# Last expert stage: the turned stream kept in SBUF and added at the end, six PSUM banks for the first products

### What is the reference?

```python
logits = jnp.einsum('bsd,de->bse', x, gate_w) + gate_b
probs = jax.nn.softmax(logits, axis=-1)
top_probs, top_idx = jax.lax.top_k(probs, 2)
top_probs = top_probs / jnp.sum(top_probs, axis=-1, keepdims=True)
dispatch = jnp.sum(jax.nn.one_hot(top_idx, n_experts) * top_probs[..., None], axis=-2)
h1 = jnp.einsum('bsd,edh->bseh', x, w1)
h2 = jnp.einsum('bsd,edh->bseh', x, w2)
hidden = jax.nn.silu(h1) * h2
expert_out = jnp.einsum('bseh,eho->bseo', hidden, w3)
return jnp.einsum('bseo,bse->bso', expert_out, dispatch)
...
t = t + _L3_ffn_ref(_ln_t(t), ...)
x = _from_tokens(t, x)
```

### Which lines change?

The turned stream is still put into banks 6 and 7 by matmuls, but ScalarE then copies both banks into SBUF (`stream_kept`, in the space of `f_both`), and VectorE adds it to the two finished sums at the very end, in place of one copy by ScalarE and one by VectorE. The sums begin with `start=True` at expert 0. So banks 6 and 7 are free at the start of the stage: the transposed gates and the spread gates of this stage lie there, and the six banks 0 to 5 serve as three pairs from piece 0 on. Three pieces instead of two come before the gates' transposes, with 3 idle products instead of 8 to fill the time; piece 3 comes ahead of the first spreads, pieces 4 and 5 between the two pairs of spreads, 6 and 7 behind them. VectorE multiplies the gates of chunks 0 and 1 behind piece 3 (before: behind piece 1), those of chunks 2 and 3 behind piece 5 (before: behind piece 3).

```diff
--- before.py
+++ after.py
@@ -332,17 +332,13 @@
             so_far = sum((f - 1) % 3 == slot for f in range(1, EXP2)) if which == 3 else 0
             return slot, so_far + (e - 1) // 3 + 1
 
-        def spread_bank(c):
-
-            return 4 + c % 2
+        def spread_bank(n, c):
+
+            return (4, 6)[n] + c % 2
 
         def pair_of(kk):
 
-            return kk % 2 if kk < CHUNKS else (kk - 4) % 3
-
-        def before_in_pair(kk):
-
-            return next((i for i in range(kk - 1, -1, -1) if pair_of(i) == pair_of(kk)), None)
+            return kk % 3
 
         def attention_steps(step):
 
@@ -484,7 +480,7 @@
                         sp.dma_start(gate_rows[slot][:, at], rows[e:e + 1, at].broadcast_to([P, TOK // 2])).then_inc(
                             S(f"gate_row{slot}_{half}"), 16)
             for half in range(2):
-                sp.wait_ge(S(("out_ready_act", "out_ready_vec")[half]), 1)
+                sp.wait_ge(S("out_ready"), half + 1)
                 s = slice(half * 512, (half + 1) * 512)
                 sp.dma_start(out[:, s], yfin[:, s]).then_inc(S("stored"), 16)
             sp.wait_ge(S("stored"), 32)
@@ -628,6 +624,10 @@
                            scale=1.0 / C).then_inc(S("ln_std"), 1)
             if table_after:
                 act.preload_act_table(table_after)
+            if n == 3:
+                act.wait_ge(S("stream_turned"), 1)
+                for half in range(2):
+                    act.activation(stream_kept(half), ps[:, 6 + half, :], ACT.Copy).then_inc(S("stream_kept"), 1)
             if n == 0:
                 for i in range(3):
                     token_high(act, i)
@@ -642,9 +642,13 @@
             act.activation(gexp[:, :, 0:experts], gexp[:, :, 0:experts],
                            (ACT.Exp, ACT.Tanh)[n]).then_inc(S("gate_exp"), 1)
 
-        def turned_gates(b):
-
-            return gT[:, 4 * b:4 * b + 4].rearrange("p q n -> p (q n)"), ps[:, 4 + b, :]
+        def stream_kept(half):
+
+            return f_both[:, 0, 8 * half:8 * half + 8].rearrange("p t c -> p (t c)")
+
+        def turned_gates(n, b):
+
+            return gT[:, 4 * b:4 * b + 4].rearrange("p q n -> p (q n)"), ps[:, (4, 6)[n] + b, :]
 
         def transposed_copy(eng, n):
 
@@ -869,13 +873,11 @@
             silu(1)
             for b in range(2):
                 act.wait_ge(S("gates_transposed"), b + 3)
-                dst, src = turned_gates(b)
+                dst, src = turned_gates(1, b)
                 act.activation(dst, src, ACT.Copy).then_inc(S("gT_ready"), 1)
             for kk in range(2, CHUNKS * EXP3):
                 silu(kk)
 
-            act.wait_ge(S("f3_out_chunk"), CHUNKS * EXP3 - 2)
-            act.activation(yfin[:, 0:512], ps[:, 6, :], ACT.Copy).then_inc(S("out_ready_act"), 1)
 
 
         def keep_clock(pe, bank, products):
@@ -922,7 +924,7 @@
             for p in range(4):
                 for t in range(2):
                     q = CT * p + 2 * t
-                    mm = pe.transpose(ps[:, 4 + p // 2, (p % 2) * 2 * P + t * P:(p % 2) * 2 * P + (t + 1) * P],
+                    mm = pe.transpose(ps[:, (4, 6)[n] + p // 2, (p % 2) * 2 * P + t * P:(p % 2) * 2 * P + (t + 1) * P],
                                       gates[:, q:q + 2].rearrange("p t c -> p (t c)"), ident)
                 if p % 2 == 1:
                     mm.then_inc(S("gates_transposed"), 1)
@@ -1064,8 +1066,9 @@
 
             for q in range(TILES):
                 c, t = of_tile(q)
-                pe.matmul(ps[C * (c % 2):C * (c % 2) + C, 6 + c // 2, t * P:(t + 1) * P], T[:, q, :], ident,
-                          start=(t == 0), stop=False, skip_group_check=True)
+                mm = pe.matmul(ps[C * (c % 2):C * (c % 2) + C, 6 + c // 2, t * P:(t + 1) * P], T[:, q, :], ident,
+                               start=(t == 0), stop=False, skip_group_check=True)
+            return mm
 
         def parity_chunk(q):
 
@@ -1086,13 +1089,13 @@
                 pe.wait_ge(S(weighed), c)
             if n == 0:
                 for o in range(2):
-                    pe.matmul(ps[:, spread_bank(c + o), :], first_row[rows_of(o), o, :],
+                    pe.matmul(ps[:, spread_bank(n, c + o), :], first_row[rows_of(o), o, :],
                               gT[rows_of(o), 2 * c:2 * c + 4, :], start=True, stop=True).then_inc(S("gates_spread"), 1)
             else:
                 for turn in range(2):
                     for d in range(2):
                         o = (d + turn) % 2
-                        mm = pe.matmul(by_parity(ps[:, spread_bank(c + d), :])[:, o], first_row[rows_of(o), o, :],
+                        mm = pe.matmul(by_parity(ps[:, spread_bank(n, c + d), :])[:, o], first_row[rows_of(o), o, :],
                                        gT[rows_of(o), 2 * (c + d):2 * (c + d) + 2, :], start=True, stop=True)
                         mm.then_inc(S(("half_spread", "gates_spread")[turn]), 1)
                     if turn == 0:
@@ -1151,12 +1154,10 @@
             def hidden(kk):
                 e, c = kk // CHUNKS, kk % CHUNKS
 
-                if before_in_pair(kk) is not None:
-                    pe.wait_ge(S("f3_glu"), before_in_pair(kk) + 1)
-                if kk == CHUNKS + 2:
-                    pe.wait_ge(S("f3_hid_ready"), CHUNKS)
-                if kk == 1:
-                    pe.wait_ge(S("logits_taken"), 3)
+                if kk >= 3:
+                    pe.wait_ge(S("f3_glu"), kk - 2)
+                else:
+                    pe.wait_ge(S("logits_taken"), 2 + kk)
                 for w in range(2):
                     for o in range(2):
                         r = rows_of(o)
@@ -1168,23 +1169,23 @@
                 e, c = kk // CHUNKS, kk % CHUNKS
                 half, bank = sums_of(c)
                 pe.wait_ge(S("f3_hid_ready"), kk + 1)
-                pe.matmul(ps[half, bank, :], out3[:, e, :], hid[kk % RING], start=False,
-                          stop=False, skip_group_check=True).then_inc(S("f3_out_chunk"), 1)
+                pe.matmul(ps[half, bank, :], out3[:, e, :], hid[kk % RING], start=(e == 0),
+                          stop=(e == EXP3 - 1), skip_group_check=True).then_inc(S("f3_out_chunk"), 1)
 
             pe.wait_ge(S("w3_loaded"), 16)
-            for kk in range(2):
+            for kk in range(3):
                 hidden(kk)
-            pe.wait_ge(S("logits_taken"), 4)
-            keep_clock(pe, 4, 8)
+            pe.wait_ge(S("stream_kept"), 2)
+            keep_clock(pe, 6, 3)
             gates_pe(pe, 1)
-
+            hidden(3)
             for c in range(0, CHUNKS, 2):
                 spread_two(pe, 1, c, "f3_hid_ready")
-                if c == 0:
-                    for kk in (2, 3):
-                        hidden(kk)
-            for kk in range(4, RING):
+                for kk in range(4 + c, 6 + c):
+                    hidden(kk)
+            for kk in range(8, RING):
                 hidden(kk)
+            pe.wait_ge(S("f3_hid_ready"), CHUNKS)
             pe.wait_ge(S("out_loaded"), 64)
             for k in range(0, CHUNKS * EXP3, GROUP3):
                 for kk in range(k, k + GROUP3):
@@ -1374,7 +1375,7 @@
             ln_pe(pe, 2)
             l3_pe(pe)
             pe.wait_ge(S("haar_added"), U)
-            start_sums(pe, plain_chunk)
+            start_sums(pe, plain_chunk).then_inc(S("stream_turned"), 1)
             keep_clock(pe, 2, 14)
             ln_pe(pe, 3)
             gate_pe(pe, 1)
@@ -1737,7 +1738,7 @@
                     tt(gates[:, :, 0:experts], gs, wide(gcol[:, 1, :], experts), ALU.mult).then_inc(S("gates_ready"), 1)
                     for b in range(2):
                         dve.wait_ge(S("gates_transposed"), b + 1)
-                        dve.tensor_copy(*turned_gates(b)).then_inc(S("gT_ready"), 1)
+                        dve.tensor_copy(*turned_gates(0, b)).then_inc(S("gT_ready"), 1)
                 else:
                     step(tt(gcol[:, 0, :], top8[:, :, 0], top8[:, :, 1], ALU.add))
                     stt(ge, wide(gcol[:, 0, :], experts), -0.5, lg, ALU.mult, ALU.add).then_inc(S("gate_shifted"), 1)
@@ -1847,7 +1848,7 @@
 
             def weigh_first(n, c, weighed):
                 dve.wait_ge(S("gates_spread"), CHUNKS * n + c + 1)
-                tt(hid[c], hid[c], ps[:, spread_bank(c), :], ALU.mult).then_inc(S(weighed), 1)
+                tt(hid[c], hid[c], ps[:, spread_bank(n, c), :], ALU.mult).then_inc(S(weighed), 1)
 
             for kk in range(CHUNKS):
                 dve.wait_ge(S("f2_act"), kk + 1)
@@ -1875,11 +1876,14 @@
                 tt(by_parity(hid[kk % RING]),
                    ps[:, 2 * pair_of(kk):2 * pair_of(kk) + 2, 2 * P:4 * P].rearrange("p o (i n) -> p o i n", n=P),
                    act_out[:, kk % 2, :].rearrange("p (o i n) -> p o i n", o=2, n=P), ALU.mult).then_inc(S("f3_glu"), 1)
-                for c in ((), (0, 1), (), (2, 3))[kk] if kk < CHUNKS else ():
+                for c in {3: (0, 1), 5: (2, 3)}.get(kk, ()):
```

(7 more changed lines are left out.)

### What did one profiled run look like?

One profiled execution on the slowest core, in us unless ns is written; L12 is line 12 of the kernel. 1 busy time (PEld: TensorE's weight loads), 2 busy tenths in 40 slices (PEclk: granted clock), 3 DMA queues, 4 the chain that ended last, 5 costly groups with the idle time before them and its releaser, 6 DMA issues.

```text
span 363.9 us, 6871 instructions
## 1 busy us (share of the span) xinstructions
PE 333.9 (92%) x2291; PEld 215.5 (59%) x2291; DVE 265.1 (73%) x677; ACT 218.6 (60%) x556; POOL 164.3 (45%) x177
## 2 busy tenths in 40 slices
PE   8986779999999999999889999967698999999996
PEld 5653356777777777767555333633466766666671
DVE  1888898898889888888665795798986754445660
ACT  1555578889898888889548563552144644443550
POOL 6000057655555555555300000050200999999994
PEclk9998668999999999999998999998999999999999
DMA  7925000000000000000000991000004966656421
GB/s 211 255 70 196 1 0 2 1 3 1 2 0 3 3 0 2 2 2 0 2 2 9 361 408 40 2 1 0 2 2 143 333 213 197 213 192 223 163 78 59
DMA packets 16275, 30.86 MB, mean 85 GB/s; under 512 B 5808, under 2 KB 9584, under 8 KB 16240
## 3 DMA queue, kind: packets, MB, share of 16 engines
q1 hardware_dynamic: 15776, 29.60, 24.6%
q10 hardware_dynamic: 464, 0.82, 1.0%
HBM read 29.70 MB, written 0.72 MB: 84 GB/s over the span
## 4 chain that ended last, share of the span: by engine, by line
PE 69%; DVE 16%; ACT 7%; issue 4%; DMA 1%; POOL 1%; SPq 0%; DVEq 0%; ACTq 0%; POOLq 0%
PE ps L1163 16%; PE ps L1171 8%; PE ps L960 7%; PE ps L990 7%; PE ps L972 6%; PE ps L1111 5%; PE ps L1118 4%; ACT va_vb L677 2%; PE ps L938 2%; PE ps L884 2%; PE ps L1268 2%; PE ps L1018 1%; PE ps L951 1%; DVE negmax L1761 1%; DMA x<-in_x 1%
## 5 line engine op out<-in xcount | busy, mean ns | idle before, releaser
L538 POOL TENSOR_TENSOR va_vb<-va_vb,rowinv 128x512 f32<-128x512 f32 x63 | 65.6, 1042 | 53.5 <-DVE rowinv L1768 53.4
L677 ACT ACTIVATE va_vb<-ps,negmax 128x256 f32<-128x256 f32 x128 | 59.6, 470 | 10.6 <-DVE negmax L1761 9.7
L817 ACT ACTIVATE wy<-ps 128x512 f32<-128x512 f32 x64 | 38.2, 597 | 45.1 <-PE ps L1163 45.1
L1163 PE MATMUL ps<-XP,early 64*128 64x256 f32 x512 | 57.5, 379 | 0.0
L1163 PEld LDWEIGHTS ps<-XP,early 64*128 64x128 f32 x512 | 46.8, 186 | 12.5 <-issue 4.9
L960 PE MATMUL ps<-keys_gates,XX 128*128 128x512 f32 x128 | 47.9, 457 | 1.2 <-ACT va_vb L677 1.1
L1761 DVE TENSOR_REDUCE negmax<-ps 128x2 f32<-128x512 f32 x64 | 44.0, 687 | 1.0
L972 PE MATMUL ps<-consts,va_vb 128*128 128x128 f32 x256 | 39.8, 278 | 5.0 <-POOL va_vb L538 2.7
L972 PEld LDWEIGHTS ps<-consts,va_vb 128*128 128x128 f32 x256 | 30.0, 148 | 13.1 <-POOL va_vb L538 5.3
L990 PE MATMUL ps<-pT,vproj 128*64 128x256 f32 x256 | 35.7, 388 | 0.0
L668 ACT ACTIVATE keys_gates<-ps 64x256 fp32r<-64x256 f32 x64 | 24.2, 378 | 8.7 <-PE ps L938 7.5
(11 more groups left out here) (335 smaller groups left out, 636.0 us busy)
## 6 DMA issues: line engine op xcount, KB each, us to landing
pT<-gates_row SPq DMA_DIRECT2D x16, 512.0 KB, 4.8
vproj<-gates_row SPq DMA_DIRECT2D x14, 512.0 KB, 5.0
gate_row_keys<-gates_row SPq DMA_DIRECT2D x14, 512.0 KB, 5.0
early<-in_f_in SPq DMA_DIRECT2D x1, 2048.0 KB, 8.1
consts<-in_consts SPq DMA_DIRECT2D x1, 813.0 KB, 6.3
x<-in_x SPq DMA_DIRECT2D x1, 512.0 KB, 4.3
w2raw<-in_f_in SPq DMA_DIRECT2D x1, 512.0 KB, 5.5
out<-in_f_out SPq DMA_DIRECT2D x1, 512.0 KB
```

Of the source, the lines that this page charges most:

```text
L538: gp.tensor_tensor(prob[:, n % 4], prob[:, n % 4], rowinv[:, n % 4, :].unsqueeze(2).broadcast_to([P, U, N]), ALU.mult).then_inc(S("p_scale ...
L677: ins = act.activation(prob[:, n % 4, h, :], ps[:, 1 + n % 2, h * N:(h + 1) * N], ACT.Exp, bias=negmax[:, n % 4, h:h + 1], accum_out=rowsu ...
L817: act.activation(act_out[:, kk % 2, :].rearrange("p (o n) -> p o n", o=2), ps[:, 2 * pair_of(kk):2 * pair_of(kk) + 2, 0:2 * P], ACT.Silu). ...
L1163: mm = pe.matmul(ps[:, 2 * pair_of(kk) + o, w * 2 * P:(w + 1) * 2 * P], w3raw[r, e, w * HID:(w + 1) * HID], pairs(c, 2)[r], start=True, st ...
```

### What were the times without the change?

| what | value |
|---|---|
| time, median of 3 runs | 366.04 us (364.96 to 366.86) |
| profiled execution: its own time | 365.75 us |
| profiled execution: span on the core | 363.9 us |
| mean granted TensorE clock | 0.967 |
| busy: PE, VectorE, ScalarE, GpSimd | 92%, 73%, 60%, 45% |
| last stage, 268.90 us to the end of the span | 95.0 us |
| of it PE busy | 90.6 us |

### What did the forecast say?

The prediction took TensorE to bound the last stage, with only its start moving: 2 x 0.88 us for two pieces, less 0.41 us for later second spreads, gives 1.35 us (0.37%) saved. It forecast 364.8 us, range 363.9 to 366.0.

### Did it help?

New time over old: 0.9956, so close to no change.

| | before | after |
|---|---|---|
| median of 20 runs each | 365.85 us (363.74 to 368.02) | 363.88 us (361.77 to 366.15) |
| ratio of the times | | 0.9956, 95% interval 0.9936 to 0.9976 |
| profiled execution: span | 363.9 us | 359.9 us |
| start of the last stage in it (first product of piece 0) | 268.90 us | 266.90 us |
| lead-in: from there to the first second product | 20.30 us | 18.53 us |

What follows compares the result with a forecast made beforehand.

Steps and rivals of the forecast that it cites:

- the one term that was off: Start of last stage: VectorE's gate multiplies behind pieces 2 and 3 start the second spreads some 0.4 us later.
- Keeping the stream out of the sums: Two ScalarE copies, about 0.6 us each, fall into a TensorE wait; at the end a 0.69 us add replaces a copy.
- GpSimd has slack: Last stage: GpSimd starts as before and waits four times for VectorE, about 3.2 us in all, not holding back the gain.
- The rival: Start of last stage: 5 fewer idle products drop the clock to 1.2 GHz, costing some 2 us: 367 us; no separate chance.
- its own sum of 1.35 us: Start of last stage: two pieces of 0.88 us less 0.41 us bring TensorE 1.35 us earlier, 0.37%.
- above or below 0.5%: Whole kernel: chance 0.19 of faster by over 0.5%, 0.77 within 0.5%, 0.04 slower by over 0.5%.

### Why was the prediction right, and the one term that was off?

**The cause.** The kernel became faster because two pieces' first products (0.88 us of TensorE each) now run in time that TensorE had spent on idle products and on waiting for the gates to be copied. TensorE bounds the last stage (busy for 90.6 of its 95.0 us before), so each piece done early ends the stage one piece sooner. Counted from its first product, the stage reached its first second product after 18.53 us instead of 20.30 us, 1.77 us sooner; this stretch is its lead-in. In it TensorE's busy time fell from 19.34 to 18.40 us, 0.94 us less, the idle products that are left out, and the time in which it stood still from 0.96 to 0.13 us, 0.83 us less for the wait. From there to the last group of second products both kernels took 69.35 us. With only one piece moved, the one that replaces idle products, the lead-in was 19.38 us.

**The banks and the order gain only together.** With the stream kept in SBUF and the gates in banks 6 and 7, but the old order, the lead-in was 20.29 us and the ratio 1.003 (0.9995 to 1.0064). With the old banks and one piece put forward, it was 20.29 us too and the ratio 1.0012 (0.9971 to 1.0052): the piece ran in the gap, and then piece 6 waited for the banks that held the spread gates, starting 1.61 us after piece 5 instead of 0.88 us. That is one order on the old banks, and others weren't run. The trace of the kernel before argues against the other piece as well: with two pairs it has to wait until VectorE has multiplied piece 0, which began at 272.33 us, while the transposes that it would have to run ahead of began at 272.57 us. Timeline before:

```profile
272.33 1.28 DVE L1875 TENSOR_TENSOR hid_al<-ps,wy 128x512 f32<-128x512 f32 x2
...
272.57 1.04 PE L925 MATMUL ps<-consts,gates 128*128 128x128 f32 x8
```

The Trainium skill says on its page Perfetto Trace Analysis, section Matmuls, that independent matmul groups should rotate through different PSUM banks, so that the evacuation of one overlaps the matmuls of the next. The trace agrees: with two pairs TensorE stood still for 0.58 us until VectorE had emptied the banks, and with three pairs from the start the ten pieces of the steady run took 8.80 us without a wait, 0.88 us each.

**Keeping the stream out of the sums is free, as forecast.** The claim was that two ScalarE copies fall into a wait for TensorE and one VectorE add replaces a copy at the end. ScalarE made the copies in 1.09 us and still waited 0.50 us for TensorE afterwards, where it had waited 1.59 us before. Timeline before, then after:

```profile
267.11 0.60 ACT L636 ACTIVATE XP<-ps 128x512 f32<-128x512 f32 x1 [1.59 <-PE ps L900]
```

```profile
263.52 1.09 ACT L630 ACTIVATE f_both<-ps 128x512 f32<-128x512 f32 x2
...
265.11 0.60 ACT L636 ACTIVATE XP<-ps 128x512 f32<-128x512 f32 x1 [0.50 <-PE ps L902]
```

From the last group of second products to the end of the span the kernel took 5.35 us before and 5.12 us after; but the kernel before with a changed order alone, which keeps the old ending, took 5.18 us. So the 0.2 us at the end is scatter and no gain of the add. The last half of the sums was ready in SBUF 2.65 us after the start of the last group of second products in both kernels (361.20 less 358.55, and 357.43 less 354.78 us). On its page PSUM — Partial Sum Buffer, section The four PSUM rules, the Trainium skill names both ways of starting a sum from a value other than 0: through TensorE with an identity matmul, or added after evacuation. This case has both, and between them, with the order left as it was, the ratio of 1.003 (0.9995 to 1.0064) can't be told from 1, and the stage took 94.83 us against 95.0.

**The term that was off.** The forecast took 0.41 us off the 1.76 us of two pieces, on the ground that VectorE would multiply pieces 2 and 3 ahead of the gates of chunks 0 and 1 and so hold up the second spreads. It didn't: they began 8.52 us into the stage, against 8.56 us before. Before the change VectorE idled 2.39 us for the first spreads; the two multiplies, 1.29 us together, fell into that wait, and the gates were multiplied in from 273.97 us, 7.07 us into the stage, against 7.11 us before (276.01 less 268.90 us). The mistake was to charge the multiplies to the path without holding them against that wait: ScalarE had both pieces' silu done 6.37 us into the stage (two back to back from 272.13 us, 1.14 us together), while the first spreads ended at 6.95 us. Without that term the sum is 1.76 us, and the lead-in measured 1.77 us. VectorE's wait before the change, in the timeline:

```profile
276.01 1.29 DVE L1850 TENSOR_TENSOR hid_al<-hid_al,ps 128x512 f32<-128x512 f32 x2 [2.39 <-PE ps L1095]
```

**GpSimd has slack, as forecast.** It waited four times for VectorE before, 3.2 us in all, and twice after, 1.6 us in all. It didn't hold the gain back. As an estimate from these waits, about 1.6 us more taken off TensorE's lead-in would use them up; no run shows that.

**The clock was no danger.** The rival, that fewer idle products would lower the granted clock, would have made the kernel slower, 367 us. The granted clock was 1.00 throughout the lead-in, whose ten pieces of the steady run kept to 0.88 us each, and with no idle products at all the lead-in was 18.58 us, still at 1.00, in the one execution that there is.

**The size against the noise.** The forecast was 364.8 us, 1.2 us less than the 366.04 us of before, although its own sum of 1.35 us gives 364.7 us. The measured ratio of 0.9956 (0.9936 to 0.9976) is 1.6 us (0.9 to 2.3 us). Both 1.35 us and the 1.76 us without the false term lie inside that interval, so the timed runs don't tell them apart, nor whether the gain is above or below 0.5%. The median of 363.88 us sits at the very edge of the range of 363.9 to 366.0 us. With this scatter it is in part luck where in the range, or just beyond it, a median falls; what bears the mechanism out is the lead-in. Runs of either kernel spread over 4.3 to 4.4 us, and the profiled ones do so ahead of the last stage, which began at 266.90 to 271.06 us in six profiles, while for kernels with the same order the lead-in agreed to 0.05 us.

### What carries over to other kernels?

When an engine bounds a long steady stage, look at its lead-in: idle fillers and waits there are worth one unit of real work each, as long as that work has buffers of its own. A new order and more buffers may each be worth nothing alone, since the first hands its gain back in the next wait for a buffer. Before charging a reordered step to the path, look at what its engine waited for there: work that fits into that wait costs nothing.

### What did the runs show of the hardware?

**The granted clock reads 1.00 where the opening matmuls ran at the lower level.** The same 8 opening matmuls, of 128x512 fp32, took 3.70 to 6.19 us in six profiled executions. The stretches view gave a granted clock of 1.00 for the first 12 us both of the kernel before (5.80 us for them) and of the one after (3.70 us). The weight loads tell another story. In the kernel before they took 0.34 us each and came every 0.86 us up to 9.08 us, and 0.19 us each from 9.86 us on; in the kernel after they took 0.19 us and came every 0.43 us from 5.58 us on. Timeline of the weight loads, before, then after:

```profile
8.23 0.34 PEld L1268 LDWEIGHTS ps<-x,early 128*128 128x128 f32 x1 [0.52 <-issue]
```

```profile
6.86 0.19 PEld L1269 LDWEIGHTS ps<-x,early 128*128 128x128 f32 x1 [0.24 <-issue]
```

Loads and products of the same shapes elsewhere say which level that is. In the same execution of the kernel before, from 249 to 252 us, the granted clock was 0.50, the level of 1.2 GHz, and the loads again took 0.34 us and came every 0.86 us:

```profile
249.77 0.34 PEld L1242 LDWEIGHTS ps<-T,consts 128*128 128x128 f32 x1 [0.52 <-issue]
```

So most of the longer opening has the pace of the 1.2 GHz level, although the record reads 1.00. Why it reached full pace later in some executions stays open.

**The opening isn't the whole scatter.** The kernel without idle products took only 4.62 us for its opening matmuls, and its last stage began latest of all, at 271.06 us. From 240 to 245 and from 250 to 255 us its granted clock was 0.50; in the same stretches of the kernel after it was 1.00 and 0.98. This lies ahead of the stage that the change is about.
